# The edge-row tables of a four-layer GNN stored with the four rows of a partition side by side

**Profiler page.** How to read it: one execution, slowest core, us unless ns; L and a number is a source line. 1 busy time by engine, 2 the same in 40 slices (tenths; PEclk the granted TensorE clock), 3 DMA queues, 4 the chain that set the end, 5 groups by cost and what they waited for, 6 DMA issues and landing times. The chain is left out here.

```text
span 11767.2 us, 229082 instructions
## 1 busy us (share of the span) xinstructions
PE 7585.5 (64%) x44602; PEld 6022.9 (51%) x44602; DVE 5922.6 (50%) x18650; ACT 3621.9 (31%) x9660; POOL 7759.3 (66%) x7071
## 2 busy tenths in 40 slices
PE   0499999988655555555515988888888633333334
PEld 0366666656555555555514777777777423333333
DVE  5433333345455555555565666666666662222224
ACT  3122222222233333333302555555555301111111
POOL 2477777763688888888825555555555447777776
PEclk9999999996677777777757999999999755555555
DMA  7277777761577878878884666666666435555554
GB/s 273 59 202 211 207 210 209 210 162 27 116 142 139 143 140 141 142 140 142 142 183 132 181 176 176 176 176 176 176 177 176 108 82 129 130 130 129 129 129 124
DMA packets 2404940, 1809.66 MB, mean 154 GB/s; under 512 B 486194, under 2 KB 2132075, under 8 KB 2404060
## 3 DMA queue, kind: packets, MB, share of 16 engines
q1 hardware_dynamic: 1821684, 1259.16, 39.0%
q0 software_dynamic: 400448, 463.57, 22.1%
q10 hardware_dynamic: 182498, 84.15, 2.9%
HBM read 1272.50 MB, written 539.95 MB: 154 GB/s over the span
## 5 line engine op out<-in xcount | busy, mean ns | idle before, releaser
L1267 POOL DMA_INDIRECT added<-e_py,e_to x1568 | 2456.7, 1567 | 498.5 <-issue 359.9
L1605 POOL DMA_INDIRECT e_got<-by_node,e_idx x1568 | 1589.1, 1013 | 1256.4 <-DVE e_idx L1634 745.9
L2133 POOL DMA_INDIRECT e_got<-by_node,e_idx x1568 | 1479.4, 943 | 583.4 <-issue 456.4
L776 POOL DMA_INDIRECT e_got<-by_node,e_idx x1568 | 1494.0, 953 | 489.3 <-issue 427.0
L1407 PE MATMUL e_pY<-e_mx,e_eq 128*128 128x130 f32 x3136 | 654.9, 373 | 1323.0 <-DVE e_mx L1344 1322.5
L1407 PEld LDWEIGHTS e_pY<-e_mx,e_eq 128*128 128x128 f32 x3136 | 567.4, 270 | 1377.5 <-issue 719.8
L2185 PE MATMUL e_pC<-ident,e_got 128*128 128x128 f32 x1568 | 435.4, 433 | 1284.7 <-DMA e_got<-by_node,e_idx 1284.7
L2185 PEld LDWEIGHTS e_pC<-ident,e_got 128*128 128x128 f32 x1568 | 280.3, 217 | 1439.8 <-issue 1222.9
L2153 DVE TENSOR_TENSOR_SCAN e_scan<-e_keep,e_scan,e_pC 128x512 f32<-128x512 bf16 x391 | 500.5, 1280 | 744.7 <-PE e_pT L2193 743.9
L1397 PE MATMUL e_pX<-e_win,e_oh 128*128 128x130 f32 x3136 | 819.6, 353 | 21.0 <-DMA e_win<-by_rank 21.0
L2170 ACT COPY e_row<-e_pT 128x512 f32<-128x512 f32 x392 | 229.8, 586 | 1821.9 <-PE e_pT L2193 1820.3
(11 more groups left out here) (345 smaller groups left out, 19737.5 us busy)
## 6 DMA issues: line engine op xcount, KB each, us to landing
edge_rows<-e_row SPq DMA_DIRECT2D x784, 256.0 KB, 2.6
e_rel<-rank_in_window SPq DMA_DIRECT2D x588, 256.0 KB
e_win<-by_rank SPq DMA_DIRECT2D x2352, 64.0 KB
edge_rows<-e_row SPq DMA_DIRECT2D x392, 288.0 KB
e_srow<-src_float SPq DMA_DIRECT2D x196, 512.0 KB
e_ea<-w_padded SPq DMA_DIRECT2D x196, 512.0 KB
e_win<-by_rank SPq DMA_DIRECT2D x1176, 65.0 KB
e_got<-by_node,e_idx POOLq DMA_INDIRECT x4704
```

What stands on the lines that cost most here:

```text
L776: pool.indirect_dma_start(out=got[b][:, j, :], out_offset=None, in_=plain, in_offset=bass.IndirectOffsetOnAxis(ap=idx[b][:, j:j + 1], axis ...
L1267: pool.indirect_dma_start(out=k.ADD[b % SETS * TPG + j], out_offset=bass.IndirectOffsetOnAxis(ap=to[b][:, j:j + 1], axis=0), in_=py[b][:, ...
L1605: pool.indirect_dma_start(out=got[b % 4][:, j, :], out_offset=None, in_=plain, in_offset=bass.IndirectOffsetOnAxis(ap=idx[b % 4][:, j:j + ...
L2133: pool.indirect_dma_start(out=got[b][:, j, :], out_offset=None, in_=plain, in_offset=bass.IndirectOffsetOnAxis(ap=idx[b][:, j:j + 1], axis ...
```

**Starting point.**

- time, median of 3: 11758.59 us (11757.1 to 11759.03)
- profiled execution, time and span: 11768.94 us, 11767.2 us
- busy share PE, DVE, ACT, POOL: 64%, 50%, 31%, 66%
- layer 0 edges, 600 to 2570 us: PE busy 1826.06 us, POOL 1480.99 us, PE clock 0.94, DMA share 0.77, 208 GB/s
- layer 2 edges, 6460 to 9270 us: PE busy 2504.93 us, ACT 1500.38 us, POOL 1543.24 us, PE clock 0.96, DMA share 0.66, 176 GB/s
- layer 3 edges, 9620 to 11600 us: PE busy 767.96 us, POOL 1466.18 us, PE clock 0.50, DMA share 0.53, 129 GB/s
- DMA packets over the span: 2404940, of which under 2 KB 2132075
- one VectorE copy of 128x104 into `last_of`: 0.26 us
- loads of `join_runs`, first issue to the first matmul on them: 9268.34 to 9275.72 us

**Reference program.**

```python
# layer 0: a maximum over the edges of a node
msg_in = jnp.concatenate([h[src], h[dst], w[:, None]], axis=1)
msg = jax.nn.relu(msg_in @ W1 + b1) @ W2 + b2
agg = jax.ops.segment_max(msg, dst, num_segments=n)
# layer 1: an attention summed by src (it has no edge-row table)
# layer 2: softmax-weighted sum over the edges of a node, 8 heads
message = msg_src[edge_src] + msg_dst[edge_dst]
rad_w = _radial_mlp(edge_scalars, fc_w1, fc_b1, fc_w2, fc_b2, fc_w3, fc_b3)
message = (message * edge_attr * rad_w) @ w_sep + b_sep
att = _segment_softmax(score, edge_dst, n_nodes)[..., None]
out = jax.ops.segment_sum(value * att, edge_dst, num_segments=n_nodes)
# layer 3: a plain sum
agg = jax.ops.segment_sum(feature[src], dst, num_segments=feature.shape[0])
h = (agg + feature) @ W.T + b
```

**Patch.** The store of a group wrote tile j, lane p to row `j*128 + p` of the group, so that each partition put down four separate rows. It now writes them to row `p*4 + j`, so that the four rows of a partition are next to each other in DRAM. The readers' indices follow: `last_of` and `head_row` are recomputed as group base + 4 x (place in the tile) + (tile in the group), and the load of the last row of each tile in `join_runs` becomes one DMA for each of the four tiles of a group, twice where there is a rest.

```diff
--- before.py
+++ after.py
@@ -255,7 +255,7 @@
                       allow_small_or_imprecise_dtypes=True).then_inc(s_ident, 1)
             pool.iota(pos[:].rearrange("q (t p) -> q t p", p=P), pattern=[[0, 16], [1, P]], base=0, channel_multiplier=0,
                       allow_small_or_imprecise_dtypes=True).then_inc(s_place, 1)
-            pool.iota(tile_row[:], pattern=[[P, 16]], base=0, channel_multiplier=2048,
+            pool.iota(tile_row[:].rearrange("q (g j) -> q g j", j=TPG), pattern=[[G, 16 // TPG], [1, TPG]], base=0, channel_multiplier=2048,
                       allow_small_or_imprecise_dtypes=True).then_inc(s_place, 1)
             pool.memset(goes[:].rearrange("q (t p) -> q t p", p=P)[:, :, P - 1], 0.0).then_inc(s_place, 1)
 
@@ -338,7 +338,7 @@
             link(dve.tensor_tensor_scan(out=end[:, ::-1], data0=goes[:, ::-1], data1=posend[:, ::-1], initial=0.0,
                                         op0=ALU.mult, op1=ALU.add))
             dve.sem_inc(s_end, 1)
-            dve.tensor_tensor(row_f[:], tile_row[:], tiles(end)[:, :, 0], ALU.add)
+            dve.scalar_tensor_tensor(out=row_f[:], in0=tiles(end)[:, :, 0], scalar=float(TPG), in1=tile_row[:], op0=ALU.mult, op1=ALU.add)
             link(dve.tensor_scalar(chain_f[:], tiles(end)[:, :, 0], float(P - 1), BIG, ALU.not_equal, ALU.mult))
             dve.tensor_copy(row_i[:], row_f[:])
             dve.tensor_tensor(chain_f[:], chain_f[:], fresh_f[:], ALU.min).then_inc(s_end, 1)
@@ -385,6 +385,8 @@
         junk2 = k.sb(c, "junk2", [P, P])
         endq, startq, flagq, preq, nq, t0, t1, zq = (k.sb(c, f"nq_{n}", [TN, P]) for n in range(8))
         offq = k.sb(c, "offq", [TN, 2])
+        last_i, in_tile, in_group, tile_i = (k.sb(c, f"last_i{n}", [P, TN], I32) for n in range(4))
+        t2, t3, t4, t5 = (k.sb(c, f"last_f{n}", [P, TN]) for n in range(4))
         first = k.sb(c, "first_end", [1, 1])
         p_t = k.ps(c, "pn_t", [TN, P])
         p_o = k.ps(c, "pn_o", [TN, 2])
@@ -538,8 +540,18 @@
             dve.tensor_scalar(t1[:], endq[:], 1.0, 0.0, ALU.subtract, ALU.max).then_inc(s_mm, 1)
             dve.wait_ge(s_tr, 3)
             dve.tensor_copy(k.rank_of[:], p_b[0][:])
-            dve.tensor_copy(k.last_of[:], p_b[1][:])
+            link(dve.tensor_copy(last_i[:], p_b[1][:]))
             dve.tensor_copy(k.has[:], p_b[2][:])
+            dve.tensor_scalar(in_tile[:], last_i[:], P - 1, None, ALU.bitwise_and)
+            dve.tensor_scalar(in_group[:], last_i[:], G - 1, None, ALU.bitwise_and)
+            link(dve.tensor_scalar(tile_i[:], last_i[:], P.bit_length() - 1, None, ALU.logical_shift_right))
+            link(dve.tensor_scalar(tile_i[:], tile_i[:], TPG - 1, None, ALU.bitwise_and))
+            for to, of in ((t2, last_i), (t3, in_group), (t4, in_tile), (t5, tile_i)):
+                last = dve.tensor_copy(to[:], of[:])
+            link(last)
+            dve.tensor_tensor(t2[:], t2[:], t3[:], ALU.subtract)
+            link(dve.scalar_tensor_tensor(out=t4[:], in0=t4[:], scalar=float(TPG), in1=t5[:], op0=ALU.mult, op1=ALU.add))
+            dve.tensor_tensor(k.last_of[:], t2[:], t4[:], ALU.add)
 
         @block.tensor
         def _(pe):
@@ -758,7 +770,7 @@
 
             def store(i, b):
                 sp.wait_ge(s_row, nth4(i, b))
-                sp.dma_start(out_rows[ds(i * (SLOTS * G) + b * G, G), :].rearrange("(j p) d -> p j d", p=P),
+                sp.dma_start(out_rows[ds(i * (SLOTS * G) + b * G, G), :].rearrange("(p j) d -> p j d", p=P),
                              row[b % 2][:]).then_inc(st[b], 16)
 
             pipelined4(sp, n, ((store, 9), (load_masks, 4), (load_pair, 0), (windows, 0)), DEEPEST)
@@ -1573,7 +1585,7 @@
             def store(i, b):
                 e = ds(i * (WIDE * G) + b * G, G)
                 sp.wait_ge(s_row, nth8(i, b))
-                sp.dma_start(out_rows[e, :].rearrange("(j p) d -> p j d", p=P), row[b % 2][:]).then_inc(st[b % 4], 16)
+                sp.dma_start(out_rows[e, :].rearrange("(p j) d -> p j d", p=P), row[b % 2][:]).then_inc(st[b % 4], 16)
 
             pipelined4(sp, n, ((store, 15), (place_pair, 2), (windows, 3), (weight_pair, 4), (masks, 4), (attr_pair, 0)), DEEPEST,
                        peel_last=True, width=WIDE)
@@ -1883,17 +1895,18 @@
         banks = [k.ps(c, f"jr_p{x}", [P, 4 * P]) for x in range(8)]
         chunks = [(x * 4, min(4, J - x * 4)) for x in range(-(-J // 4))]
         NC = len(chunks)
-        loaded = 16 * (2 + (rest > 0))
+        loaded = 16 * (1 + TPG * (1 + (rest > 0)))
         width = lambda j: P if j < full else rest
 
         @block.sync
         def _(sp):
             sp.wait_ge(s_m, 3)
-            ends = rows.rearrange("(t e) d -> t e d", e=P)[:, P - 1, :]
-            sp.dma_start(last_rows[:, 0:full, :], ends[0:full * P].rearrange("(j p) d -> p j d", p=P)).then_inc(s_ld, 16)
+            ends = rows.rearrange("(g p j) d -> g p j d", p=P, j=TPG)[:, P - 1, :, :]
+            for j in range(TPG):
+                sp.dma_start(last_rows[j::TPG, 0:full, :], ends[0:full * (P // TPG), j].rearrange("(x g) d -> g x d", g=P // TPG)).then_inc(s_ld, 16)
+                if rest:
+                    sp.dma_start(last_rows[j:rest:TPG, full, :], ends[full * (P // TPG):, j]).then_inc(s_ld, 16)
             sp.dma_start(chain_m[:, 0:NT], k.CHAIN.partition_broadcast(P)).then_inc(s_ld, 16)
-            if rest:
-                sp.dma_start(last_rows[0:rest, full, :], ends[full * P:]).then_inc(s_ld, 16)
             sp.wait_ge(s_ld, loaded)
 
         @block.gpsimd
@@ -2107,7 +2120,7 @@
             def store(i, b):
                 e = ds(i * (2 * G) + b * G, G)
                 sp.wait_ge(s_row, nth(i, b))
-                sp.dma_start(out_rows[e, :].rearrange("(j p) d -> p j d", p=P), row[b][:]).then_inc(st[b], 16)
+                sp.dma_start(out_rows[e, :].rearrange("(p j) d -> p j d", p=P), row[b][:]).then_inc(st[b], 16)
 
             def body(i):
                 for b in range(2):
```

**Estimate beforehand.** SyncE's issue queue was taken to pace layer 2, GpSimd's nearly unbroken gather issue to fill layers 0 and 3. Terms -27 - 15 - 10 + 6 = -46 us gave 11715 us, range 11610 to 11768 us.

**Outcome.** The kernel needs nearly the same time, 0.27% less.

| | before | after |
|---|---|---|
| time, median of 11 each, us | 11759.03 (11755.25 to 11770.21) | 11731.08 (11724.97 to 11738.33) |
| ratio | | 0.9973, 95% interval 0.9965 to 0.9981 |
| profiled span, us | 11767.2 | 11731.0 |
| DMA packets | 2404940 | 1953422 |
| layer 2 edges, 6460 to 9270 us: DMA share | 0.66 | 0.62 |

The kernel got 28 us faster, 0.27%. The packets fell by 451,518, close to the 1176 stores times 384 pieces, with the same bytes.

What follows compares the result with a forecast made beforehand.

Steps and rivals of the forecast that it cites:

- That SyncE and not the visible wait holds layer 2: Layer 2: SyncE's back-to-back queue sets the pace, not ScalarE's 473.3 us wait; otherwise up to 150 us could come back.
- the store lands late mainly because it is issued late: Layer 2: ScalarE's wait comes mainly from late issue of the store; a faster landing doesn't shorten SyncE's queue.
- The layer 2 term: SyncE's queue in layer 2: store issue shorter by 0.07 us, times 392, is 27 us less.
- The reason given for the shorter issue: Layer 2 stores: issue takes 0.41 us for 512 pieces, against 0.34 us for a load of 128.
- Layers 0 and 3: GpSimd's gathers: less DMA load gives back part of 62 and 127 us of idle time, 15 and 10 us.
- The additions: Before barriers, outside the loops: six more issues of 0.41 us and eleven VectorE operations of about 0.26 us, some 6 us.
- The rest of the stage's pace: Layer 2: two groups take 13.5 us against 14.3 per pair over the stage; the rest is mask load and loop's end.

**Why the prediction was right, and where its terms were off.**

The kernel got faster by 28 us, 11759.03 to 11731.08 us, and the cause is SyncE's queue in layer 2. That queue sets the pace of the stage, and the new store takes less of it: its issue went from a median of 0.407 to 0.363 us, 392 times, and other instructions of the same queue got shorter with it. The stage shrank by 39.3 us in the profile, and all the rest of the program together grew by 3. With the store of layer 2 alone put back to the old order of rows, the gain was gone (ratio 1.0002 to the kernel before, 0.9993 to 1.0011).

**That SyncE and not the visible wait holds layer 2** was the step on which the forecast stood, and it held. The profile shows ScalarE waiting 473.3 us of 1500 us for stores to land, with TensorE stopping behind it for 164.3 us, and this looks like the limit. It is not: with four row buffers in place of two that wait vanished and the time stayed (ratio 0.9997, 0.9988 to 1.0006). SyncE itself waits nowhere from 6600 to 9000 us, though it waits 1415.9 us for ScalarE in layer 3. One more register load in SyncE's queue for each group, about 0.61 us each, made the stage 226 us longer, 95% of what was put in. That the store lands late mainly because it is issued late, as the prediction had it, was not tested by itself; what is shown is that its landing does not set the pace.

**The layer 2 term** was 27 us, from an issue that would fall from 0.41 to 0.34 us in each of 392 groups. It fell by 0.044 us in the median; added up over the stage, the issues of the store took 12.6 us less. The stage fell by 39. The step that missed is that the store's own issue was the only thing that could shorten this queue; a lighter load of the DMA engines was given no part in it. Added up from SyncE's instructions, the other 27 us are 16.4 us in the register loads that fetch each window's place, 4.1 us in the branches at the loop's end, 3.7 us in the issues of the windows and 2.4 us in all the rest. Against the changed kernel with its old store in layer 2 the same sums are 14.5 us for the store's issues and 9.7, 3.7, 4.0 and 1.3 us for the others, 33 us together. How load gets into this queue the runs show too: a register load takes 262 ns at best, but some 600 ns in the mean when it starts 1.2 us after a store was issued, with the load of the places between; with the new store it was 497 ns in place of 586. With 196 DMAs ahead of the stage in both kernels, half the store's bytes and pieces took this load from 603 to 290 ns, and 80.9 us off the stage with an issue of the same 0.407 us; 79.2 of them were register loads. For the change itself, which keeps the bytes, the size of this part is not settled: with 196 DMAs ahead of the stage the register loads gave 3 us in place of 10 to 16, and the stage 19 us in place of 33 to 39. Why such a load runs long is open.

**The reason given for the shorter issue**, 128 pieces and not 512, was wrong or at least not enough. A store of 256 pieces in the old order of rows took the same 0.407 us as one of 512. What the runs show is that the old order costs 0.41 us at 512 pieces and at 256, and the new one 0.36 us; what in the pattern does it wasn't tried.

**Layers 0 and 3** were to give back 15 and 10 us of GpSimd's waits. They gave 2.9 and 0.7 us. GpSimd's idle time in those stages was 489.3 and 583.4 us before and 489.1 and 582.6 us after, though the DMA share of layer 0 fell from 0.77 to 0.72. From profile to profile the length of these stages scatters by 4 to 8 us with the same store, so 2.9 and 0.7 us are not clear of zero. The waits that were to shrink, 62 and 127 us of idle time that didn't end at GpSimd's own issue, were in layer 0 short handshakes with VectorE and TensorE (29.0 and 21.9 us, 0.3 us at the longest), and not waits for data; reading them as DMA waits was the error. What sets the pace of these two stages wasn't tested. With the store of layer 2 alone put back, the new stores of layers 0 and 3 in place, the time was the old one (ratio 1.0002, 0.9993 to 1.0011).

**The additions** were put at 6 us and came to 7: 2.0 us ahead of layer 0's first store and 5.0 us around `join_runs`, where each of the eight strided loads took 0.65 us of the queue and not 0.41; a match this close is partly luck, as the lengths of other stretches scatter by a few us from profile to profile.

**The rest of the stage's pace**, 14.3 us a pair of groups against 13.5 us in the row that was read, was put down to the mask load and "the loop's end". The loop's end is a stop of about 2.6 us behind SyncE's branch, once in 8 groups. With 196 DMAs ahead of the stage it went, together with every packet of the instruction queue, and 128.6 us of 2805.0 with it, of which 104 are the branches' own. The Trainium skill, "Runtime: NRT & Kernel Launch", section "Instruction fetch mechanics", has a rule for this: "A taken branch whose target isn't in the current 2-page window forces a DMA fetch of the target page before execution can continue". The traces agree as far as they go: 126 instruction packets in 1500 us where the stop is there, none where it isn't. In each of 41 turns one of these packets started within SyncE's stop. Whether the branch's target lay outside the window isn't shown.

The errors offset each other in part, which is luck: 39 for 27 in layer 2, 4 for 25 in layers 0 and 3, 7 for 6 added. So 46 us were forecast, 36 came in the profile, and 28 in the medians. The profiled execution of the kernel before was 10 us above its median of 11 and that after 2 us, so 39 us for the stage may be some us too much; against the kernel with the store of layer 2 alone put back it is 33. And 46 us off 11758.59 are 11713 us, not the 11715 that was written.

**What to carry to other kernels.**

SyncE's queue, which only issues DMAs, showed no busy time on the page here, and no wait either where it was the limit. So look for such a queue by adding up the steps of its instructions, and by asking in which stages it doesn't wait: it had no wait in layer 2 and 1415.9 us in layer 3. Take a wait for a landing as late issue until the store is seen to be issued on time. In this kernel larger pieces paid through what they took off the queue that sets the pace; in the other two stages, where SyncE's queue waits for others, the same change was worth nothing that could be measured. To test such a wait, give it more buffers and see whether the time moves, before working on the transfer.

**What was not expected of the hardware.**

- A stop of about 2.6 us behind SyncE's branch at each turn of a loop of 8 groups, with one instruction packet in it, was gone with 196 DMAs ahead of the loop. With it went 128.6 us of a stage of 2805 us: more than three times the change under study.
- A store of 256 pieces took SyncE as long to issue as one of 512, 0.407 us; the row order that lets a partition's rows join took 0.363 us.
- Halving the bytes and pieces of the store, one of seven kinds of transfer in the stage, took 80.9 us from the stage with its own issue unchanged. 79.2 us of them were SyncE's register loads, of which those 1.2 us behind a store fell from 603 to 290 ns.
